# The product of scanned states with C, made per state instead of per pair

### What does this kernel compute?

```python
def step(state, xs):
    d_t, B_t, C_t, u_t = xs
    dA = jnp.exp(d_t[..., None] * A)
    state = dA * state + (d_t * u_t)[..., None] * B_t[:, None, :]
    y_t = jnp.einsum('bdn,bn->bd', state, C_t)
    return (state, y_t)
...
_, ys = jax.lax.scan(step, init, xs)
y = jnp.swapaxes(ys, 0, 1) + u * D_param
y = y * jax.nn.silu(gate)
return y @ W_out.T
```

### What does the change do?

The product of a pair, one instruction on 128x1024, becomes two on 128x512, one for each state. Each waits for its own scan; the first of them also waits for the slot of g, and its wait for the scan is written ahead of that one. The second signals that the pair is done. In the first layer, two waits ahead of the output product change places.

```diff
@@ -670,8 +670,8 @@
+                    dve.wait_ge(s_rms, n)
                     dve.wait_ge(s_ho, n)
-                    dve.wait_ge(s_rms, n)
                     tt_(hout[:, r, :], ps[:, OUT_BANK, :], rms[:], ALU.mult).then_inc(s_hout, 1)
@@ -2100,10 +2100,13 @@
-                        dve.wait_ge(s_sum, m * 8 + (ORDER_Y.index((p + 4) % 8) + 1 + (8 if p >= 4 else 0)))
-                        dve.wait_ge(s_scan, m * NS + (2 * p + 2 + 8))
-                        h2 = ps[:, HB + 2 * (p % 2):HB + 2 * (p % 2) + 2, :]
-                        tt_(g[:, p % 4, :, :], h2, rep[:, NS + 2 * p:NS + 2 * p + 2, :], ALU.mult).then_inc(s_g, 1)
+                        for i in range(2):
+                            n = 2 * p + i
+                            dve.wait_ge(s_scan, m * NS + (n + 1 + 8))
+                            if i == 0:
+                                dve.wait_ge(s_sum, m * 8 + (ORDER_Y.index((p + 4) % 8) + 1 + (8 if p >= 4 else 0)))
+                            ins = tt_(g[:, p % 4, i, :], ps[:, HB + n % 4, :], rep[:, NS + n, :], ALU.mult)
+                        ins.then_inc(s_g, 1)
```

### Where does the old version spend its time?

How to read it: one execution, slowest core, us unless ns; L and a number is a source line. 1 busy time by engine, 2 the same in 40 slices (tenths; PEclk the granted TensorE clock), 3 DMA queues, 4 the chain that set the end, 5 groups by cost and what they waited for, 6 DMA issues and landing times.

```text
span 3343.7 us, 32667 instructions
## 1 busy us (share of the span) xinstructions
PE 2997.4 (90%) x9564; PEld 1758.6 (53%) x9564; DVE 2479.2 (74%) x2615; ACT 1622.8 (49%) x2939; POOL 1919.3 (57%) x978
## 2 busy tenths in 40 slices
PE   2699999899799999997999999989999988898898
PEld 1344444587355555774555558645555543343376
DVE  2546554345799998458999974599999579999935
ACT  1332332134577775325666653367777445444422
POOL 6133230000599997007999960089999469999800
PEclk9899999999899999998999999989999989899899
DMA  8423421398022222632222226212322323354352
GB/s 224 77 63 70 82 51 38 112 335 293 27 95 104 102 102 97 228 111 87 105 101 96 105 104 228 77 54 98 105 105 105 134 89 128 114 184 139 114 176 82
DMA packets 139946, 396.31 MB, mean 119 GB/s; under 512 B 15750, under 2 KB 31680, under 8 KB 127424
## 3 DMA queue, kind: packets, MB, share of 16 engines
q1 hardware_dynamic: 130624, 361.45, 31.1%
q0 software_dynamic: 9216, 33.56, 5.2%
HBM read 306.87 MB, written 88.08 MB: 118 GB/s over the span
## 4 chain that ended last, share of the span: by engine, by line
PE 21%; DVE 19%; POOL 9%; issue 8%; ACT 2%; DMA 1%; DVEq 0%; POOLq 0%; SPq 0%; ACTq 0%
DVE l_ps L2092 14%; PE l_ps L1558 12%; POOL l_dBu L1332 7%; DVE l_g L2106 4%; PE l_ps L1375 3%; PE l_ps L1528 2%; PE l_ps L1481 2%; PE l_ps L1438 1%; PE l_ps L1389 1%; POOL l_g L1316 1%; POOL l_s L1324 1%; ACT l_ps L1827 0%; DMA l_w_out_rows<-in_w_out 0%; POOL l_s L1350 0%; DVE l_xl L1996 0%
## 5 line engine op out<-in xcount | busy, mean ns | idle before, releaser
L2092 DVE TENSOR_TENSOR_SCAN l_ps<-l_ps,l_dBu 128x512 f32<-128x512 f32 x1024 | 1196.1, 1214 | 7.4 <-POOL l_dBu L1344 7.1
L1332 POOL TENSOR_TENSOR l_dBu<-l_s,l_rep 128x2048 f32<-128x2048 f32 x256 | 1168.0, 4563 | 14.5 <-DVE l_ps L2092 14.0
L1528 PE MATMUL l_ps<-l_g,l_ident 128*128 128x512 f32 x1536 | 776.2, 632 | 163.2 <-DVE l_g L2106 163.0
L1827 ACT ACTIVATE l_ps<-l_s,l_cols 128x512 f32<-128x512 f32 x1024 | 684.6, 684 | 410.3 <-DVE l_g L2106 380.3
L2106 DVE TENSOR_TENSOR l_g<-l_ps,l_rep 128x1024 f32<-128x1024 f32 x512 | 627.0, 1225 | 41.3 <-PE l_ps L1528 5.0
L1389 PE MATMUL l_ps<-l_Th,l_w_in_parts 128*128 128x512 f32 x1536 | 592.0, 442 | 0.1
L1528 PEld LDWEIGHTS l_ps<-l_g,l_ident 128*128 128x128 f32 x1536 | 297.3, 199 | 500.1 <-issue 309.2
L1324 POOL TENSOR_TENSOR l_s<-l_s,shared 128x512 f32<-128x512 f32 x64 | 81.5, 1273 | 636.3 <-DVE l_rep L2067 407.4
L1389 PEld LDWEIGHTS l_ps<-l_Th,l_w_in_parts 128*128 128x128 f32 x1536 | 288.6, 188 | 133.5 <-issue 78.7
L1316 POOL TENSOR_TENSOR l_g<-l_g 128x512 f32<-128x512 f32 x256 | 327.5, 1279 | 37.6 <-DVE l_g L2106 28.3
L1389 PE MATMUL l_ps<-l_Tl,l_w_in_parts 128*128 128x512 f32 x768 | 300.1, 391 | 0.0
(11 more groups left out here) (250 smaller groups left out, 4138.6 us busy)
## 6 DMA issues: line engine op xcount, KB each, us to landing
l_w_in_parts<-w_in_split SPq DMA_DIRECT2D x96, 1024.0 KB, 5.1
l_ring<-in_w_out SPq DMA_DIRECT2D x128, 256.0 KB, 3.2
l_w_out_rows<-in_w_out SPq DMA_DIRECT2D x46, 512.0 KB, 3.8
l_ring<-in_w_in SPq DMA_DIRECT2D x32, 512.0 KB, 5.3
w_in_split<-l_wh SPq DMA_DIRECT2D x32, 512.0 KB, 5.8
w_in_split<-l_wl SPq DMA_DIRECT2D x32, 512.0 KB, 6.9
gates<-l_sg_new SPq DMA_DIRECT2D x64, 256.0 KB, 2.0
l_sg_old<-gates SPq DMA_DIRECT2D x64, 256.0 KB, 2.8
```

What stands on the lines that cost most here:

```text
L1332: nc.gpsimd.tensor_tensor(dBu[:, q % 2, :, :], du[:, par, :].unsqueeze(1).to_broadcast([P, 4, BANK]), rep[:, 4 * q:4 * q + 4, :], ALU.mult)\
L1528: ins = nc.tensor.matmul(ps[:, YB, :], ident[:], g[:, p % 4, n, :], start=(at_ == 0 and n == 0), stop=False)
L1827: nc.scalar.activation(ps[:, HB + n % 4, :], delta[:, par, :], ACT.Exp, scale=column(j, A_0 + n))\
L2092: nc.vector.tensor_tensor_scan(ps[:, HB + n % 4, :], ps[:, HB + n % 4, :], dBu[:, (n // 4) % 2, n % 4, :], 0.0, ALU.mult, ALU.add)\
```

### How long did it take before?

| What | Value |
|---|---|
| time, median of 3 runs | 3351.09 us (3348.37 to 3355.53) |
| profiled execution, its own time | 3345.52 us |
| its span in the trace | 3343.7 us |
| VectorE (DVE) busy | 2479.2 us, 74% |
| TensorE (PE) busy | 2997.4 us, 90% |
| GpSimd (POOL) busy | 1919.3 us, 57% |
| ScalarE (ACT) busy | 1622.8 us, 49% |
| scans (L2092), 1024 of them | 1196.1 us busy, 1214 ns each |
| products with C (L2106), 512 of them | 627.0 us busy, 1225 ns each, 41.3 us idle before them |
| 1000 to 1100 us (unit 0), busy in 100 us | DVE 98.99, PE 96.03, POOL 95.36, ACT 69.90 |
| 1700 to 1800 us (unit 1) | DVE 97.72, PE 95.75, POOL 97.48, ACT 70.26 |
| 2900 to 3000 us (unit 3) | DVE 95.47, PE 92.15, POOL 94.07, ACT 48.36 |

### Did it help?

Run time went down by 1.1%.

The time fell to 3311.19 us (median of 4 runs, 3307.44 to 3313.48) from 3349.73 us (4 runs, 3347.24 to 3355.53): ratio 0.9885, 95% interval 0.9868 to 0.9902. The profiled execution took 3309.21 us.

The account below looks back on a forecast made before the run. VectorE, busy 98.99 us of 100, was taken as the bound. Units 0 and 2 at 11 us each, unit 1 next to nothing and unit 3 near 6 us summed to 28 us, cut to 19 us: 3332 us, range 3316 to 3351.

Parts of the forecast that it names:

- VectorE sets the pace in units 0 and 2: Where the change acts, VectorE sets the pace: busy 98.99 us of 100 from 1000 to 1100 us, 3.51 us a pair.
- The early start: First half starts 0.09 us before the second scan's record ends, not 0.03 us after: 0.12 us won a loop pair.
- The price of the split: Two product halves hold VectorE 2 x 0.60 = 1.20 us instead of 1.14 us: 0.06 us lost a pair.
- the net gain per pair: Early start less the split's cost: 0.06 us a pair in the loops, 0.13 us in the unrolled code.
- The cut from 28 to 19 us: Sum over the units, 28 us, lowered to 19 us for what GpSimd, about 95% busy, and TensorE, 96%, hold back.
- That unit 1 gains next to nothing: In unit 1 VectorE already waits for GpSimd's dBu, 0.32 us before one scan, so next to no gain.
- That unit 3 gains about 6 us because GpSimd caps it: Unit 3, all unrolled, could gain 128 x 0.13 = 17 us, but GpSimd, busy 94%, should cap it near 6 us.
- The way to the other side: Second half starts only after the first drains, or dispatch costs some 0.1 us: 512 pairs lose about 0.05 us each, 3375 us.

### Why was the prediction right in direction and too small in size?

A pair is two scans and their product with C; eight pairs make a tile and 16 tiles a unit (ten of them in a loop and six written out, in unit 3 all written out).

**The main cause.** A VectorE instruction that waits for the signal of the one just in front of it stops the engine. Before, the product waited for the second scan and started 1.241 us after that scan's start in the loops, 1.310 us in the written-out code; now its first half waits only for the first scan and starts after 1.115 us. With the product split, each half waiting for its own scan and the waits in the old order, the kernel took 3312.46 us; with the split kept and the first half waiting for the second scan, as the whole product had done, it took 3375.92 us. What the first half waits for is worth 63 us. The split itself cost 26 us (3349.76 to 3375.92 us), so 37 us were left. The order of the waits and the exchange of two waits in the first layer, the other parts of the change, are worth nothing: with both the kernel took 3311.19 us, without either 3312.46 us, and the new order without the split took 3353.66 us.

**That VectorE sets the pace in units 0 and 2** was right. The prediction read it from VectorE's 98.99 us busy in 100. Each of their pairs got shorter by what VectorE's own sequence got shorter, 0.083 us in the loops and 0.152 us in the written-out code, and with one exception all of their tiles that another follows now take 27.43 or 27.44 us, eight pairs of 3.43 us.

**The early start,** forecast to win 0.12 us a pair in the loops and 0.19 us in the written-out code, was right: from the second scan's start to the product it was 1.241 and 1.310 us, and is 1.115 us everywhere. The Trainium skill ("Perfetto Trace Analysis", section "DVE / Act Engine Instruction") says that a VectorE record runs on until the writes are acknowledged, while the next instruction may begin to read before that. The trace agrees: a scan's record is 1.21 us, and the next scan starts after 1.13 us.

**The price of the split,** forecast at 0.06 us a pair, was right for the split alone, 0.063 us, but in the change it was 0.043 us (1.184 us from the first half to the next scan, against 1.141 us for the whole product). Most of the difference is in the first half: with its waits over it held VectorE 0.590 us, and where it had stopped for the second scan's signal 0.608 us. So the net gain per pair was 0.083 and 0.152 us where 0.06 and 0.13 us were forecast: 14 us for each of units 0 and 2, not 11.

**The cut from 28 to 19 us** was the step that failed. The prediction had added up 28 us for the four units and took 9 us off for what GpSimd, about 95% busy, and TensorE, 96%, would hold back; it gave no wait or row for these 9 us. In units 0 and 2 neither held anything back but 0.16 us in a single tile. The busy times from 1000 to 1100 us after the change show that VectorE is the full one (us in 100: TensorE, its weight loads, VectorE, ScalarE, GpSimd; then TensorE's clock, the DMA share and GB/s):

```profile
1000.00:1100.00 100.00, 98.69 (x301) 55.57 (x299) 99.93 (x118) 72.03 (x141) 97.86 (x40) 1.00 0.31 109
```

GpSimd's groups from 950 to 1250 us show where its spare time was, first in the kernel before:

```profile
L1350 POOL TENSOR_TENSOR l_s<-l_spl,l_s 128x512 f32<-128x512 f32 x10 | 12.9, 1293 | 10.3 <-ACT l_spl L1654 10.3
```

and after the change:

```profile
L1350 POOL TENSOR_TENSOR l_s<-l_spl,l_s 128x512 f32<-128x512 f32 x11 | 14.2, 1287 | 5.4 <-ACT l_spl L1654 5.3
```

Its sum for delta, an addition once a tile, waited 1.03 us for ScalarE (10.3 us in 10 tiles). The loop's tiles got 0.67 us shorter, and 0.49 us of waiting a tile is still left. The 5% in which GpSimd stood idle was spare time, and at 98% it still holds up no one. TensorE went from 96.03 to 98.69 us in 100 and did not hold VectorE back there either.

Without that cut the forecast is 28 us. The four units gained 41 us: the pairs of units 0 and 2 gave 6 us more than forecast, unit 1 gave 3 us and unit 3 gave 4 us more. The median time fell by 38.5 us.

**That unit 1 gains next to nothing** was nearly right, 3.0 us of the 14 us that its pairs could have gained (80 at 0.083 us, 48 at 0.152 us). GpSimd is the limit there, as forecast: it has to add the past state in units 1 and 3 (the scan runs over two sequences of 1024 tokens, not four of 512), and most of that unit's loop tiles take 28.5 to 28.9 us before and after. VectorE's scans in that unit, before and after the change:

```profile
L2092 DVE TENSOR_TENSOR_SCAN l_ps<-l_ps,l_dBu 128x512 f32<-128x512 f32 x256 | 299.1, 1214 | 5.6 <-POOL l_dBu L1344 5.4
...
L2092 DVE TENSOR_TENSOR_SCAN l_ps<-l_ps,l_dBu 128x512 f32<-128x512 f32 x256 | 299.3, 1215 | 14.7 <-POOL l_dBu L1344 13.1 <-ACT l_ps L1827 0.8
```

The wait for GpSimd's inputs grew from 5.4 to 13.1 us: 7.7 us of VectorE's gain turned into waiting.

**That unit 3 gains about 6 us because GpSimd caps it** was wrong in the cause and low in the size: it gained 10.1 us of the 19.5 us that 128 pairs at 0.152 us make. VectorE's groups in unit 3, two lines before and two after the change:

```profile
L2092 DVE TENSOR_TENSOR_SCAN l_ps<-l_ps,l_dBu 128x512 f32<-128x512 f32 x256 | 298.9, 1213 | 1.6 <-POOL l_dBu L1344 1.6
L2106 DVE TENSOR_TENSOR l_g<-l_ps,l_rep 128x1024 f32<-128x1024 f32 x127 | 155.3, 1223 | 17.5 <-PE l_ps L1528 5.0 <-DVE l_ps L2092 0.5
...
L2092 DVE TENSOR_TENSOR_SCAN l_ps<-l_ps,l_dBu 128x512 f32<-128x512 f32 x256 | 298.8, 1212 | 4.5 <-ACT l_ps L1827 3.5 <-POOL l_dBu L1344 1.0
L2108 DVE TENSOR_TENSOR l_g<-l_ps,l_rep 128x512 f32<-128x512 f32 x255 | 161.4, 673 | 7.6 <-PE l_ps L1528 7.6
```

The products wait 7.6 us for TensorE's sums (5.0 us before), the scans 3.5 us for ScalarE and 1.0 us for GpSimd (1.6 us before). These are 5.5 us more waiting, over half of the 9.4 us that are missing, and none of the increase is a direct wait for GpSimd. Another 3 us are in eight of the 128 pairs, where VectorE does normalisation work between the second scan and the product. There the scan's signal had come before the product's turn even before the change, so there was nothing to win: these eight pairs took 36.7 us together before and 38.4 us after.

**The way to the other side, a second half that starts only once the first has drained,** did not happen: the second half starts 0.590 us after the first, before the first one's record of 0.67 us ends. That the split with the old wait took 3375.92 us, close to the 3375 us named for this case, is chance: there it is the first half that waits.

### What carries over to other kernels?

On an engine that sets the pace, look at what the instruction right behind a producer waits for: if it is that producer's own signal, put other ready work between the two, or split the consumer so that its first part needs only older results. Keep it from delaying what other engines wait for: with the whole product moved one scan later the kernel took 3427.5 us and lost 78 us. And before a gain is cut for another engine that is 95% busy, look for that engine's own waits in the stretch: here 1.03 us of waiting in a tile of 28.10 us was enough for a gain of 0.67 us. That such a wait is always spare time is not shown; in unit 1 GpSimd, at 97%, was the limit.

### What was not expected?

Which of two waits is written first changes how the program is built, and with opposite effect in loops and in written-out code. In the built program before, as the trace's records of VectorE's sequencer show, the loop's product carried the wait for the scan itself and the wait for the sum stood in front of it as an instruction of its own; in the written-out code it was the other way round. Where the wait that ends last is the one that stands apart, the product of 128x1024 started 0.07 us (written out, 1.310 against 1.241 us after the second scan's start) or 0.09 us later (loop, 1.328 against 1.241 us); exchanging the two lines alone exchanged the delays, and the kernel took 3353.66 us instead of 3349.76 us.

More instructions were faster: VectorE went from 2615 to 3127 of them. The Trainium skill ("VectorE: DVE Perf Modes", section "Rules for kernel authors") advises for chained operations: "Minimize op *count*, not sems". Here the measurement says otherwise: a wait on the engine's own last signal, taken off each of 512 pairs, was worth 63 us, and the 512 instructions more cost 26 us. Each pair signals its end once, before as after; it is the wait that cost.
